# A graph network's attention and mean layers: row scaling before paired one-hots, and a bias in three bf16 parts

**Trace summary.** One profiled execution on the slowest core, in us unless ns is written; L12 is line 12 of the kernel. 1 busy time (PEld: TensorE's weight loads), 2 busy tenths in 40 slices (PEclk: granted clock), 3 DMA queues, 4 the chain that ended last, 5 costly groups with the idle time before them and its releaser, 6 DMA issues.

```text
span 3237.7 us, 46265 instructions
## 1 busy us (share of the span) xinstructions
PE 2375.1 (73%) x8350; PEld 1607.7 (50%) x8351; DVE 1568.5 (48%) x4479; ACT 351.1 (11%) x832; POOL 1606.4 (50%) x1642
## 2 busy tenths in 40 slices
PE   1567899766788856887778988795666666666887
PEld 0345567444566534555555654443444444445444
DVE  4233455323344323455558526515666666663455
ACT  0000111000001100111112323220000000002212
POOL 0777777577777577776510003307776545420000
PEclk9878999878999878899998988886556555565788
DMA  4333444233344333333311010004443333310000
GB/s 146 102 109 113 119 123 126 81 107 111 118 124 123 104 105 109 116 116 103 92 41 22 6 34 19 16 3 120 119 120 102 88 82 88 80 48 2 8 16 16
DMA packets 149647, 265.24 MB, mean 82 GB/s; under 512 B 45500, under 2 KB 98789, under 8 KB 149602
## 3 DMA queue, kind: packets, MB, share of 16 engines
q0 software_dynamic: 75264, 207.23, 22.8%
q1 hardware_dynamic: 51588, 35.15, 3.8%
q10 hardware_dynamic: 22750, 22.40, 2.3%
HBM read 248.44 MB, written 16.23 MB: 82 GB/s over the span
## 4 chain that ended last, share of the span: by engine, by line
POOL 27%; PE 27%; issue 22%; DVE 13%; DVEq 5%; SPq 3%; ACT 1%; DMA 1%; POOLq 0%; ACTq 0%
POOL G L546 26%; PE PS L1566 9%; PE PS L1330 6%; PE PS L1620 2%; DVE bigv L815 1%; DVE bigv L817 1%; DVE oh L962 1%; PE PS L1633 1%; POOL bigv L554 1%; DVE ed L949 1%; SPq L456 1%; PE PS L1540 1%; PE PS L1533 1%; DVE bigx L1063 1%; PE PS L1625 1%
## 5 line engine op out<-in xcount | busy, mean ns | idle before, releaser
L546 POOL DMA_INDIRECT G<-tab,idx x1176 | 1118.6, 951 | 525.7 <-issue 474.7
L1330 PE MATMUL PS<-G,oh 128*125 x2928 | 855.2, 446 | 381.1 <-SPq L434 319.8
L1330 PEld LDWEIGHTS PS<-G,oh 128*125 128x125 f32 x2928 | 605.0, 217 | 599.6 <-issue 503.5
L714 DVE TENSOR_SCALAR oh<-iota,boff,dstf 128x125 f32<-128x125 f32 x1464 | 442.4, 359 | 777.5 <-PE PS L1330 713.7
L1566 PE MATMUL PS<-bigq,oh 128*125 x976 | 430.6, 617 | 233.4 <-DVE ed L949 231.2
L566 POOL DMA_INDIRECT G<-gtab,idx x392 | 416.6, 1063 | 363.5 <-ACTq L1223 162.0
L1566 PEld LDWEIGHTS PS<-bigq,oh 128*125 128x125 f32 x976 | 284.4, 305 | 311.8 <-issue 245.6
L554 POOL TENSOR_TENSOR bigv<-bigv 125x512 f32<-125x512 f32 x25 | 35.5, 1422 | 376.4 <-DVE bigv L872 376.4
L962 DVE TENSOR_SCALAR oh<-iota,boff,dstf 128x125 f32<-128x125 f32 x488 | 158.8, 358 | 62.9 <-PE PS L1566 60.3
L965 DVE TENSOR_TENSOR bigq<-G,bigq x122 | 149.6, 1226 | 14.6 <-issue 8.2
L941 DVE TENSOR_SCALAR bigq<-bigq,dcol (+1 forms) x122 | 48.3, 396 | 125.5 <-issue 87.6
(11 more groups left out here) (323 smaller groups left out, 2519.0 us busy)
## 6 DMA issues: line engine op xcount, KB each, us to landing
G<-tab,idx POOLq DMA_INDIRECT x1176, 2.7
bigq<-drow SPq DMA_DIRECT2D x98, 125.0 KB
st<-tab ACTq DMA_DIRECT2D x75, 125.0 KB
G<-gtab,idx POOLq DMA_INDIRECT x392
tab<-ho ACTq DMA_DIRECT2D x50, 125.0 KB
bigq<-in_x_dram SPq DMA_DIRECT2D x5, 625.0 KB
tab<-bigx SPq DMA_DIRECT2D x5, 625.0 KB
xs<-in_x_dram ACTq DMA_DIRECT2D x25, 125.0 KB
```

What stands on the lines that cost most here:

```text
L546: pool.indirect_dma_start(out=G[:, t % SLOTS, 0:D], out_offset=None, in_=tab[L][:, :], in_offset=bass.IndirectOffsetOnAxis(ap=idx[:, t:t + ...
L714: dve.tensor_scalar(oh[:, u, :], iota[:, :], boff[:, ds(b, 1)], dstf[:, ds(q % NG * U + u, 1)], ALU.add, ALU.is_equal).then_inc(s_onehot[L ...
L1330: m = pe.matmul(sums_of(L, b), oh[:, u, :], G[:, ring(q, u), 0:D + 1].rearrange("p a d -> p (a d)"), start=first and u == 0, stop=False, s ...
```

**Timings so far.**

| | before |
|---|---|
| time, median of 3 runs | 3236.36 us |
| the profiled execution's own time | 3239.48 us |
| its span | 3237.7 us |
| mean granted TensorE clock | 0.814 |
| PE busy | 2375.1 us (73%) |
| DVE busy | 1568.5 us (48%) |
| POOL busy | 1606.4 us (50%) |
| ACT busy | 351.1 us (11%) |

**Computes.**

```python
def _sage_conv(x, src, dst, Wl, bl, Wr, num_nodes):      # three mean layers
    msg = x[src]
    agg = segment_sum(msg, dst, num_segments=num_nodes)
    deg = segment_sum(jnp.ones((src.shape[0],)), dst, num_segments=num_nodes)
    mean = agg / jnp.maximum(deg, 1.0)[:, None]
    return jnp.einsum('nd,od->no', mean, Wl) + bl + jnp.einsum('nd,od->no', x, Wr)

def _gat_forward(x, edge_index, W, att_src, att_dst, bias):   # one attention layer, 4 heads of 64
    h = (x @ W).reshape(n, HEADS, HID)
    a_src = jnp.einsum('nhf,hf->nh', h, att_src)
    a_dst = jnp.einsum('nhf,hf->nh', h, att_dst)
    ...                                             # each node also gets an edge to itself
    e = jax.nn.leaky_relu(a_src[src] + a_dst[dst], 0.2)
    num = jnp.exp(e - segment_max(e, dst)[dst])
    alpha = num / segment_sum(num, dst)[dst]
    out = segment_sum(alpha[:, :, None] * h[src], dst)
    return jax.nn.relu(out.reshape(n, HEADS * HID) + bias)
```

**Change tried.** In the attention layer the scaling of the rows comes ahead of the one-hots. The one-hots of two tiles are written by one comparison of tensors, of the block's node numbers (written once a block into `iotab`) with the edges' destinations, both read with a stride of zero; a pair waits for the matmul that last read its second slot, and TensorE waits for the pair. Three views into `bigq` move by 24 to 120 columns. In the mean layers the bias is split ahead of the layers, by 21 small VectorE instructions and a memset, into three bf16 parts whose sum is the fp32 value, one to a partition, and the one-row fp32 matmul becomes a three-row bf16 one.

```diff
+        iotab = sb("iotab", [128, 2, P])
...
-        bl = sb("bl", [1, 3, D])
+        bl = sb("bl", [3, 3, D])
+        blh = sb("blh", [3, 3, D], BF16)
+        onesh = sb("onesh", [3, P], BF16)
...
-        wh = bigq[:, 1024:1024 + 2 * U * GW].rearrange("p (u d) -> p u d", u=2 * U)
-        ohT = bigq[0:P, 3200:3712].bitcast(BF16).rearrange("p (k e) -> p k e", k=2)
-        dr = bigq[0:P, 3712:3712 + AHEAD * U * ET // 2].bitcast(F16).rearrange("p (k e) -> p k e", k=AHEAD)
+        wh = bigq[:, 1000:1000 + 2 * U * GW].rearrange("p (u d) -> p u d", u=2 * U)
+        ohT = bigq[0:P, 3080:3592].bitcast(BF16).rearrange("p (k e) -> p k e", k=2)
+        dr = bigq[0:P, 3592:3592 + AHEAD * U * ET // 2].bitcast(F16).rearrange("p (k e) -> p k e", k=AHEAD)
...
+        s_bias_parts = sem("s_bias_parts")
...
+        s_block_iota = sem("s_block_iota")
...
-                sp.dma_start(bl[:, k, :], I[f"L0_gnn_b{k+1}l"].rearrange("(a d) -> a d", a=1)).then_inc(s_sage_w, 16)
+                sp.dma_start(bl[:, k, :], I[f"L0_gnn_b{k+1}l"].rearrange("(a d) -> a d", a=1).broadcast_to((3, D))).then_inc(s_sage_w, 16)
...
+            n = 0
+            rest1, rest2, acc = [t[0:3, 0:D] for t in (ty, xs, xls)]
+            for k in range(3):
+                b, bh = bl[:, k, :], blh[:, k, :]
+                mid = x1s[0:3, 0:D // 2].bitcast(BF16)
+                dve.tensor_copy(bh, b).then_inc(s_bias_parts, 1)
+                dve.wait_ge(s_bias_parts, n + 1)
+                dve.tensor_tensor(rest1, b, bh, ALU.subtract).then_inc(s_bias_parts, 1)
+                dve.tensor_scalar(acc, bh, ident[0:3, 0:1], None, ALU.mult).then_inc(s_bias_parts, 1)
+                dve.wait_ge(s_bias_parts, n + 3)
+                dve.tensor_copy(mid, rest1).then_inc(s_bias_parts, 1)
+                dve.wait_ge(s_bias_parts, n + 4)
+                dve.tensor_tensor(rest2, rest1, mid, ALU.subtract).then_inc(s_bias_parts, 1)
+                dve.scalar_tensor_tensor(out=acc, in0=mid, scalar=ident[0:3, 1:2], in1=acc, op0=ALU.mult, op1=ALU.add).then_inc(s_bias_parts, 1)
+                dve.wait_ge(s_bias_parts, n + 6)
+                dve.scalar_tensor_tensor(out=bh, in0=rest2, scalar=ident[0:3, 2:3], in1=acc, op0=ALU.mult, op1=ALU.add).then_inc(s_bias_parts, 1)
+                n += 7
+                dve.wait_ge(s_bias_parts, n)
+            dve.memset(onesh[:, :], 1.0).then_inc(s_bias_parts, 1)
...
-                for u in range(U):
-
-                    dve.wait_ge(s_summed[3], n * U + u + 1)
-                    dve.tensor_scalar(oh[:, u, :], iota[:, :], boff[:, ds(b, 1)], dstf[:, ds(q % NG * U + u, 1)], ALU.add, ALU.is_equal).then_inc(s_onehot[3], 1)
                 w = wh[:, ds(n % 2 * U, U), :]
                 dve.wait_ge(s_edge_w, n * 4 + 3)
                 dve.tensor_tensor(w[:, :, 0:D].rearrange("p u (h f) -> p u h f", h=4), G[:, ds(q % AHEAD * U, U), 0:D].rearrange("p u (h f) -> p u h f", h=4),
                                   w[:, :, D:GW].rearrange("p u (h f) -> p u h f", f=1).broadcast_to((128, U, 4, 64)), ALU.mult).then_inc(s_edge_w, 1)
+                dve.wait_ge(s_block_iota, b + 1)
+                for u in range(0, U, 2):
+                    dve.wait_ge(s_summed[3], n * U + u + 2)
+                    dve.tensor_tensor(oh[:, u:u + 2, :], iotab[:, ds(b % 2, 1), :].broadcast_to((128, 2, P)),
+                                      dstf[:, ds(q % NG * U + u, 2)].rearrange("p (u n) -> p u n", n=1).broadcast_to((128, 2, P)), ALU.is_equal).then_inc(s_onehot[3], 1)
                 if nb is not None:
                     weights(nb, nq)
+            def begin(b):
+                dve.tensor_scalar(iotab[:, ds(b % 2, 1), :].rearrange("p a n -> p (a n)"), iota[:, :], boff[:, ds(b, 1)], None, ALU.add).then_inc(s_block_iota, 1)
...
-            stream(dve, lambda b: None, edges, lambda b: None, finish)
+            stream(dve, begin, edges, lambda b: None, finish)
...
+            pe.wait_ge(s_bias_parts, 22)
...
-                        pe.matmul(O, ones[:, :], bl[:, L, :], start=False, stop=False)
+                        pe.matmul(O, onesh[:, :], blh[:, L, :], start=False, stop=False)
...
-                    pe.wait_ge(s_onehot[3], n * U + u + 1)
+                    pe.wait_ge(s_onehot[3], n * 2 + u // 2 + 1)
```

**After the run.** Run time went down by 2.5%.

The changed kernel takes 3153.65 us (median of 4 runs, 3150.92 to 3156.41) against 3237.88 us for the kernel before on the same chip: a ratio of 0.9746, 95% interval 0.9733 to 0.9759, 84 us less. The forecast was 3180 us.

The account below looks back on a forecast made before the run. It took the TensorE-VectorE ring to bound attention steps, except in the first 200 us, where gathers did. Its sum was 3236 + 5 - 52 - 10, about 3180 us, range 3130 to 3222.

Parts of the forecast that it names:

- this ring and its breaking: Attention stage: matmuls, fourth one-hot, scaling, matmuls again bound each 5.9 us step; moving the scaling out saves about 1.3 us.
- price of a step paced by VectorE: Attention stage after the change: 3.3 us of today's VectorE work plus two comparisons at 0.50 us each, 4.3 us.
- some 36 of the 122 steps stay at that pace: First 200 us of the attention stage: gathers without slack set the pace, so no gain; 5 us added for delayed gathers.
- worth it only where TensorE trails the gathers, 8 or so blocks of each layer: 10 us: Mean layers: the bias matmul in bf16 saves 0.45 us a block in those blocks, 10 us in all.
- preparation on VectorE: Making the bias parts hides behind the first gathers; no time was added for it.
- The other steps of the stage: Attention stage after its first 200 us: of 86 steps about 40 gain 1.3 us each, 52 us.
- the last steps of the blocks: Later attention stage: a block's last step and the next's first are VectorE's alone with the block's finish; no gain counted.
- The strongest counter-case: Attention stage: paired comparisons beside the scaling cost each of 98 gathered groups 1 us, ring's gain lost: 3275 us; slower 0.10.

**Why the prediction was right in its mechanism and wrong in two of its terms.**

The main cause of the 84 us is the place of the scaling. Before, each step was a ring: TensorE's last matmul freed the last one-hot's slot, VectorE wrote it and only then scaled the rows, and only then could TensorE go on. TensorE stood idle for 233 us ahead of its 122 bursts, 1.9 us a step; 108 us are left. With the scaling ahead of the one-hots, and the one-hots left single, the kernel took 3177.5 us instead of 3237.5, 60 us less. With the comparisons paired but the scaling left behind them it took 3220.6, 17 us less (both had the bias part, worth 3 us, as well), and TensorE's wait stayed (69.4 us in the first 200 us of the stage, 72.0 before). The prediction named this ring and its breaking; that step held. Its price of a step paced by VectorE, 4.3 us, was near: 4.12 us measured, since a comparison of 250 elements takes 0.41 us and not 0.50.

**The first failed step: "some 36 of the 122 steps stay at that pace", at plus 5 us.** The forecast held that in the first 200 us of the stage GpSimd's gathers set the pace already, so that the change could save nothing there. It read 35 gathers in 50 us, 39.3 us busy and a 0.3 us gap after each, as gathers without slack. They had slack, hidden in their own durations. A gather takes 0.95 us; those that began inside a scaling were recorded until 0.81 to 0.83 us after its end (33 of 34 in these 200 us), up to 1.96 us. One in nearly every step was held up so, and the mean rose to 1.12 us, which filled whatever time the ring left. With a quarter of the gathers left out, the same 200 us still held 35 steps, and GpSimd showed 63.4 us of waiting for slots. Once the ring was broken, 40 steps fitted in instead of 35, with a mean of 1.03 us a gather. At 5.0 us instead of 5.7 a step, the first 35 steps save 25 us (200 less 35 x 200/40) where the forecast added 5.

**The second: "worth it only where TensorE trails the gathers, 8 or so blocks of each layer: 10 us".** The forecast took 10 us off the three mean layers for the bias matmul in bf16. The kernel before, given that alone, measured 3 us less (ratio 0.999, 0.9981 to 0.9999), and even that isn't seen in the mean layers, which were no shorter: 1600.1 to 1603.5 us in three profiled kernels with the fp32 bias, 1605.0 to 1609.4 in four with bf16 parts. The matmul shrank from two records to one (0.69 to 0.32 us in the timeline), and a block in which TensorE is the limit from 11.4 to 11.0 us. But the gathers, 1.25 us each, set most of the layers' time. The first layer did become about 2 us shorter (495.6 to 496.1 us in the four kernels, 497.5 to 499.3 in the three), and the third lost more than that: from the last of these matmuls in the second layer to the last in the third, 598.4 to 602.7 us against 590.7 to 594.4. Why the third is longer wasn't tested. The 8.1 us of preparation on VectorE cost nothing that shows: they lie ahead of the first gather, which waits for the table's transfer. That they would cost nothing the forecast had said, though it put them behind the first gathers.

The other steps of the stage were forecast to save 52 us. They saved about 65: the stage's 90.1 us less the 25 above. Part of this is the faster step (4.14 us in the 38 fast steps behind 2400 us of the profile), part the last steps of the blocks, which the forecast left alone and which went from 7.25 to 7.03 us. Since the stage of unchanged code came out at 717.4 and at 732.3 us in two executions, each of these terms is uncertain by several us.

So 3180 us was 26 us high: 30 us in the first steps and 13 in the later ones, less 12 for the mean layers (the stage began 1.6 us later instead of 10 earlier); that makes 31, and the two profiled executions lie 88.5 us apart where the medians lie 84 apart. That the mean layers gave nothing hid a part of what the attention stage gave beyond the forecast; to that extent 3180 us came near by luck. The strongest counter-case, gathers held up 1 us more by the paired comparisons back to back with the scaling, didn't come: over the whole stage a gather took 1.063 us on the mean before and 1.059 after, in its first 200 us 1.12 and 1.03. Its price of 3275 us doesn't follow from its own terms: 98 us more with the ring's gain lost would be 3334 us, or 3324 with the 10 us for the bias taken off.

It stays open why the attention part without the bias part measured 3140.6 us, 13 us under the whole change, when the bias part alone costs nothing on the old kernel. The two profiled executions lie 11.1 us apart: 8.0 us of it are in the attention stage (634.2 against 642.2 us), whose code is the same, and the mean layers took 4.9 us less (1600.1 against 1605.0).

**What to carry to other kernels.**

Where two engines hand work to each other in a loop, write down the ring: an instruction that needs nothing from the other engine belongs ahead of the wait, not behind it, and moving it can be worth more than shortening it (60 us against 17 here, both with the bias part). Before calling an engine full because its busy time and its gaps add up, look at the spread of one instruction's durations: a 0.95 us gather that takes up to 1.96 us once a step is a wait that the profile counts as work. Take a part of that engine's work away; if the pace stays, it wasn't the limit.

**What the runs showed of the hardware that was not expected.**

VectorE's scaling, with two operands in SBUF, holds up a gather that GpSimd begins while it runs. The timeline of the kernel before:

```profile
2249.56 1.23 DVE L965 TENSOR_TENSOR bigq<-G,bigq  x1 [0.15 <-issue]
2250.29 1.31 POOL L566 DMA_INDIRECT G<-gtab,idx  x1 [0.30 <-issue]
...
2254.41 0.95 POOL L566 DMA_INDIRECT G<-gtab,idx  x1 [0.30 <-issue]
...
2255.56 1.23 DVE L965 TENSOR_TENSOR bigq<-G,bigq  x1
2255.67 1.94 POOL L566 DMA_INDIRECT G<-gtab,idx  x1 [0.30 <-issue]
...
2261.26 1.23 DVE L965 TENSOR_TENSOR bigq<-G,bigq  x1 [0.15 <-issue]
2261.71 1.59 POOL L566 DMA_INDIRECT G<-gtab,idx  x1 [0.30 <-issue]
```

The three end 0.81 to 0.82 us after their scaling: 2251.60 against 2250.79, 2257.61 against 2256.79, 2263.30 against 2262.49. From 2200 to 2300 us all 17 gathers that began inside a scaling did so. In the kernel after, a gather that begins together with it goes through:

```profile
2257.88 1.26 DVE L985 TENSOR_TENSOR bigq<-G,bigq  x1 [0.19 <-issue]
2257.88 0.95 POOL L571 DMA_INDIRECT G<-gtab,idx  x1 [0.30 <-issue]
...
2263.08 1.26 DVE L985 TENSOR_TENSOR bigq<-G,bigq  x1 [0.19 <-issue]
2263.09 0.95 POOL L571 DMA_INDIRECT G<-gtab,idx  x1 [0.30 <-issue]
```

There the steps that wait for gathers fall into time with them, 5.2 us from scaling to scaling, and the scaling takes 1.26 us instead of 1.23. The Trainium skill's page "SBUF — State Buffer", section "SBUF: two separate sides", states that VectorE and GpSimd share a pair of ports, that whichever starts first has it for its whole instruction, and that VectorE instructions with two SBUF inputs count against GpSimd instructions that read SBUF. This case's trace agrees for a gather that starts second, in the rows of the kernel before. It doesn't agree the other way round: from 2200 to 2840 us in the kernel before, 54 scalings began while a gather ran, and they took 1.22 to 1.24 us and the gathers 0.94 to 1.00, as if alone; nor is a gather held that starts within 0.01 us of the scaling, as in the last rows.

One stretch of the third mean layer ran at a lower granted clock with the bf16 bias (as above, a mean between the levels of 2.4 GHz, 1.00, and 1.2 GHz, 0.50). From 1500 to 1600 us, the kernel before:

```profile
1500.00:1600.00 100.00, 76.24 (x317) 54.84 (x317) 52.52 (x168) 14.99 (x42) 57.02 (x59) 0.95 0.31 93
```

and with the bias part alone:

```profile
1500.00:1600.00 100.00, 74.02 (x298) 53.91 (x297) 52.15 (x167) 14.10 (x38) 55.11 (x57) 0.91 0.31 89
```

The three profiled kernels with the fp32 bias show 0.95 there, the four with bf16 parts 0.88 to 0.91, and fewer matmuls done in the same 100 us (294 to 313 against 317 to 328). TensorE was busy for 74.0 to 77.7 us of it in all seven. From 1300 to 1400 us there is no such split (0.88 to 0.93 against 0.91 to 0.93). The lower clock may have a part in the third layer's longer time; it was seen, not tested.
